# The batch loop written out on every engine: thirteen looped iterations become straight code

### What is the reference?

```python
xn = _layernorm(x)
# retention branch, 16 heads, masked with a decay per head
qk = einsum('bhsd,bhtd->bhst', rotary(q), rotary(k)) * mask
qk = qk / clip(abs(qk.sum(-1)), 1.0)
s = silu(g) * groupnorm(qk @ v) @ Wo + bo
# attention and a mixture of experts
attn = softmax(einsum('bshd,bthd->bhst', q, k) * scale)
X = xn + (attn @ v) @ wo
h2 = rmsnorm(X)
combine = top-2 of 8 experts by softmax(h2 @ router_w)
moe = swiglu(h2, shared) + sum_e combine[e] * swiglu(h2, expert e)
out = x + s * silu(X + moe)
```

### What was edited?

`iterations` is called by all five programs (SyncE, TensorE, VectorE, ScalarE, GpSimd). The loop over registers becomes a Python loop, so that iterations 2 to 14 are emitted thirteen times with numbers in place of register expressions. The work, its order on each engine and the waits are as before.

```diff
             iteration(0, True, False, False)
             iteration(1, True, True, False)
-            with eng.Fori(2, B - 1) as i:
+            for i in range(2, B - 1):
                 iteration(i, True, True, True)
             iteration(B - 1, True, True, True, last=True)
             iteration(B, False, True, True)
             iteration(B + 1, False, False, True)
```

### Where does the old version spend its time?

The page is one execution under the profiler, slowest core; times in us unless marked ns, Lnnn a source line. Parts: engine busy times, 40 slices in busy tenths (PEclk is TensorE's granted clock), DMA queues, the critical chain, the costliest instruction groups (busy, mean ns, idle before and its releaser), DMA issues.

```text
span 2596.6 us, 43899 instructions
## 1 busy us (share of the span) xinstructions
PE 2310.8 (89%) x14308; PEld 1208.6 (47%) x14308; DVE 1649.7 (64%) x2971; ACT 1018.1 (39%) x1634; POOL 769.0 (30%) x756
## 2 busy tenths in 40 slices
PE   4888999989899998899989899998999989899986
PEld 2445454454544445454454545445454444545442
DVE  5546676675766757576675766667576675767643
ACT  1243435343342434435344343434435344343431
POOL 0211323233332323333233332323323233332322
PEclk8577999898998989999898998999899898999989
DMA  5010211202021020201102021030201102020101
GB/s 156 2 57 12 72 37 47 63 23 77 20 71 39 24 88 16 85 20 55 55 22 81 17 81 32 23 87 19 81 20 59 51 22 81 17 86 22 39 28 38
DMA packets 94981, 124.92 MB, mean 48 GB/s; under 512 B 13984, under 2 KB 43424, under 8 KB 94752
## 3 DMA queue, kind: packets, MB, share of 16 engines
q1 hardware_dynamic: 76320, 88.26, 11.5%
q10 hardware_dynamic: 18432, 33.56, 4.5%
HBM read 82.71 MB, written 39.06 MB: 47 GB/s over the span
## 4 chain that ended last, share of the span: by engine, by line
PE 70%; DVE 14%; issue 12%; ACT 2%; POOL 1%; DVEq 1%; DMA 0%; ACTq 0%; POOLq 0%; SPq 0%
PE psum L512 64%; DVE mx L974 5%; PE psum L518 4%; DVE hid L1091 2%; PE psum L661 1%; POOL hid L1494 1%; ACT arena L1272 1%; DVE rsc L935 1%; DVE hid L1085 1%; ACT hid L1341 1%; DVE xn_b L1027 0%; ACT vt L1254 0%; DVE topi L1057 0%; DVE Y L1097 0%; DVE kd L917 0%
## 5 line engine op out<-in xcount | busy, mean ns | idle before, releaser
L1272 ACT ACTIVATE arena<-psum 128x1024 f32<-128x1024 f32 x512 | 525.2, 1026 | 858.6 <-PE psum L512 857.0
L974 DVE TENSOR_REDUCE mx<-psum 128x2 f32<-128x1024 f32 x512 | 623.2, 1217 | 191.7 <-PE psum L512 189.2
L1494 POOL TENSOR_TENSOR hid<-hid,wbc 128x512 f32<-128x512 f32 x256 | 340.5, 1330 | 955.1 <-DVE hid L1091 819.7
L935 DVE TENSOR_TENSOR rsc<-psum,causal 128x512 f32<-128x512 f32 x256 | 176.8, 691 | 312.8 <-PE psum L512 312.3
L512 PE MATMUL psum<-arena,vt 128*26 128x512 f32 x2048 | 315.0, 691 | 42.4 <-issue 40.1
L512 PE MATMUL psum<-akp,aqp 24*128 24x512 f32 x1024 | 314.7, 538 | 36.9 <-DVE mx L974 25.7
L1085 DVE SCALAR_TENSOR_TENSOR hid<-hid,psum 128x512 f32<-128x512 f32 x288 | 197.5, 686 | 213.8 <-ACT hid L1341 212.1
L512 PE MATMUL psum<-hid,w_down 128*128 128x512 f32 x576 | 329.8, 655 | 1.3 <-POOL hid L1494 1.3
L512 PE MATMUL psum<-qd,krm 32*128 32x128 f32 x2048 | 307.5, 293 | 7.2 <-ACT Us L1290 7.2
L512 PEld LDWEIGHTS psum<-qd,krm 32*128 32x128 f32 x2048 | 277.4, 200 | 48.3 <-issue 28.4
L1470 POOL TENSOR_TENSOR gn<-gn,neghalf 128x16 f32<-128x16 f32 x64 | 185.8, 2903 | 375.7 <-DVE gn L959 374.2
(11 more groups left out here) (178 smaller groups left out, 2904.9 us busy)
## 6 DMA issues: line engine op xcount, KB each, us to landing
wbc<-d_w ACTq DMA_DIRECT2D x128, 256.0 KB, 3.4
aqp<-d_aq SPq DMA_DIRECT2D x256, 48.0 KB
akp<-d_ak SPq DMA_DIRECT2D x256, 48.0 KB
d_aq<-aq_hi SPq DMA_DIRECT2D x32, 256.0 KB, 2.9
d_ak<-ak_hi SPq DMA_DIRECT2D x32, 256.0 KB, 3.6
x_in<-in_x SPq DMA_DIRECT2D x16, 256.0 KB, 2.9
d_aq<-aq_lo SPq DMA_DIRECT2D x16, 256.0 KB, 3.1
d_ak<-ak_lo SPq DMA_DIRECT2D x16, 256.0 KB, 3.9
```

The costliest lines, as they stand in the source:

```text
L935: v.tensor_tensor(rsc[:, h % 2, :].rearrange(cs, c=NT), bankof(use).rearrange(cs, c=NT), causal[:].unsqueeze(1).to_broadcast([P, NT, P]), ...
L974: v.tensor_reduce(mx[:, i, h:h + 2], pair(use), AX_X, ALU.max).then_inc(*read(use))
L1272: a.activation(PT[:, k:k + 2, :], pair(use), ACT.Exp).then_inc(*read(use))
L1494: p.tensor_tensor(t, t, wbc[:, e % WB, :], ALU.mult).then_inc(hidw.sem, 1)
```

### How long did it take before?

| what | value |
|---|---|
| time, median of 3 runs | 2609.54 us (2594.69 to 2610.86) |
| time of the profiled execution | 2598.37 us |
| its span | 2596.6 us |
| TensorE matmul (PE) busy | 2310.8 us (89%) |
| VectorE (DVE) busy | 1649.7 us (64%) |
| ScalarE (ACT) busy | 1018.1 us (39%) |
| GpSimd (POOL) busy | 769.0 us (30%) |
| mean granted TensorE clock | 0.922 |
| chain that ended last, by engine | PE 70%, DVE 14%, issue 12% |
| instruction fetch, queues q8 and q14 | 149 packets of 2.44 MB together, 80 of 0.66 MB |

### Faster or slower?

Faster: a run takes 3.4% less time than it did.

| | before | written out |
|---|---|---|
| time, median | 2603.03 us (4 runs, 2594.69 to 2610.86) | 2512.43 us (4 runs, 2510.38 to 2526.85) |
| span of the profiled execution | 2596.6 us | 2510.2 us |
| TensorE matmul busy | 2310.8 us | 2268.7 us |
| TensorE idle in front of "issue" | 40.1 us, 12 times | none |
| mean granted TensorE clock | 0.922 | 0.939 |

The ratio is 0.966, 95% interval [0.961, 0.972]: the kernel is faster by 3.4%. The page of the kernel after: busy time by engine.

A forecast was written before the change was run, and what follows sets the result against it. TensorE, with 89% of the span, was taken to bound the kernel. Twelve jumps back at 8 us (mean about 8.3) gave 96 us saved, register arithmetic nothing: 2510 us predicted, range 2490 to 2545.

The forecast's parts named there:

- A jump is a hole of 3 to 4 us on TensorE: At the loop's jumps back, TensorE stands 3.04, 3.33 and 3.55 us in "issue"; straight code has no such hole.
- The hole also costs clock: Behind a jump, the same 43 matmuls are busy 13.53 or 9.33 us, against 7.70 at full clock in written-out code.
- the bad form: Jump back with matmuls behind it at granted clock 0.59, costing 8.9 us; most jumps were taken to be such.
- the mild one: Jump back with matmuls behind it at granted clock 0.87, costing 5.0 us.
- its mean of 8.3 us a jump: Mean cost of a jump back, from nine periods of 154.8 us against a clean iteration of about 146.5 us.
- the term: The twelve jumps back between loop passes, priced at 8 us each, 96 us saved.
- the upper part of its range: Of 2490 to 2545 us: jumps whose slow clock returns elsewhere once TensorE no longer rests.
- a clean iteration of 146.5 us: Loop iteration left once the jump's cost is taken off, about 146.5 us for both forms of jump.
- Register arithmetic was given nothing: Address and count arithmetic in registers goes too, priced at nothing because it runs on engines that wait for TensorE anyway.
- That clean looped and written-out iterations take the same time: Clean periods of looped and written-out iterations agree, given as support for pricing register arithmetic at nothing.
- The rival: Thirteen times the code outruns instruction fetch: two holes per iteration, about 100 us more, 2710 us; slower by over 1% 0.03.

### Why was the prediction right, and where it was not?

The forecast was 2510 us (2490 to 2545); the kernel went from 2603.0 to 2512.4 us.

**The cause.** The twelve jumps back of the loop are what cost the time. With the register arithmetic kept in twelve iterations but one jump left of twelve, the kernel took 2510.7 us; with five jumps left, 2549.5 us; with all twelve, 2608 us. Where one jump was left, the iteration that begins with it took 155.7 us, its neighbours 146.5 and 146.9.

**A jump is a hole of 3 to 4 us on TensorE.** So forecast from the chain of waits, and so it was: before, TensorE stood 40.1 us in twelve holes of "issue" (time in which it waited for nothing that the profile shows); written out, in none. The Trainium skill (Runtime: NRT & Kernel Launch, "Instruction fetch mechanics") says that prefetch of instructions is sequential and that a taken branch whose target isn't held makes the engine stand until the page has been fetched. The traces agree as far as they show: TensorE has no such hole where code runs straight on, into the loop, out of it or anywhere in the written-out kernel, and one at every jump back, of 3.0 us and more. That the hole is the fetch itself is argued from this, not shown; the trace names no cause for "issue". The Trainium skill (Advanced Engine Details and Errata, "Control Flow Timing") gives about 108 ns to a compare-and-branch; against a hole of 3.3 us the branch alone would not make it, though no run here times a branch by itself.

**The hole also costs clock.** So forecast, with 8.9 us for a jump in the bad form and 5.0 in the mild one, hole and slow matmuls together. Shown apart from the jump: with twelve holes of 1.7 us on average put into the written-out kernel, no branch near them, iterations 2 to 14 took 52.9 us longer, of which 20.3 are the holes and 32.0 the same matmuls at a worse clock. Behind one hole 41 matmuls took 12.3 us at 0.52 of the clock, behind another 7.1 us at full clock. In the change itself the thirteen iterations lose 40.1 us of holes and, in sum, 40.4 us of matmul busy time (1838.8 against 1798.4). The gain in clock at the seams is larger than that sum: seven iterations without the later fall have 136.3 us of matmul busy time each, and thirteen like them would have 66.7 us less than before. Per jump that is 3.3 us of hole and about 5.5 us of clock.

**The sum.** The forecast priced each of the twelve jumps at 8 us, 96 us in all, and had no other term; from the start of 2609.5 us that gives 2513.5, and the forecast of 2510 goes by its mean of 8.3 us a jump. In the profiled executions the thirteen iterations gave 85.4 us. Thirteen good iterations with constants would take 13 x 146.0 = 1898 us; before they took 2007.4, that is 109 us more. Twelve jump iterations of 155.2 us against the 146.5 of good iterations with registers are 104 us, so the term was short by 8 us, at 8.7 us a jump. About 5 us are the registers and the mix of slightly shorter and longer good iterations. Against that stand 24 us which were not in the sum: six of the thirteen written-out iterations take 149 to 150 us, since TensorE's clock falls to about half in the part where it waits in turn for VectorE's maxima and the router. The prediction knew this only as the upper part of its range (jumps whose slow clock returns elsewhere once TensorE no longer rests). The step that missed is this one, that a clean iteration of 146.5 us would be had thirteen times; the terms come to 104 + 5 - 24 = 85 us, not 96. That 2510 lies beside 2512 is in part luck. The profiled execution of the kernel before was one of its quicker ones (2598.4 us): the medians differ by 90.6 us (2603.0, 4 runs), and by 96 us if the before is the 2608.4 us that thirteen further runs gave, so a term too small and a cost left out happened to meet. The falls vary: with two passes of the loop no iteration took 149 or 150 us, and that kernel was as fast in spite of its jump and its registers.

**Register arithmetic was given nothing.** Nearly right: 0.3 to 0.4 us an iteration, 4 to 5 us in all. The reason given, that the arithmetic runs on engines that wait for TensorE anyway, does not cover TensorE's own program, which works out the counts that it waits for in registers too; there as well it measured this little. That clean looped and written-out iterations take the same time was stated without a row; they measured 146.8 and 146.5 us.

**It was taken as TensorE's jump alone.** The forecast read only TensorE's holes. With TensorE alone written out the kernel took 2537.2 us: 25 of the 96 us between 2608 and 2512 need the other engines too. VectorE's own holes of 3.3 us and more (41.0 us in twelve) come to show as soon as TensorE no longer stands: TensorE waits 18.9 us longer for VectorE's maxima. With the four others written out and TensorE in the loop it took 2631.6 us, 0.7% slower than before, so their jumps cost nothing beside TensorE's; TensorE's holes were then 4.6 us on average instead of 3.3. The reason for that growth stays open.

**The rival.** The prediction's way to the other side, that thirteen times the code would outrun instruction fetch, with two holes in every iteration and 2710 us, did not come about: TensorE has not one "issue" hole, and the instruction queues moved fewer packets than before (180 against 229).

### What carries over to other kernels?

In a kernel whose busiest engine sets the time, look at the chain of waits at the seam between two passes of a loop: an "issue" hole there, beside none where the same code runs straight on, prices a jump, and the granted clock behind it gives the rest of the price, here more than the hole itself (5.5 us against 3.3). Two passes with six iterations in the body were as fast as writing out all thirteen (2511 against 2512 us), so here it is the number of jumps that has to go, not the registers, and on the engines that feed TensorE as well as on TensorE (2537 us with TensorE alone written out). When holes go, look for where the clock falls next before summing the whole of it as gain.

### What did the hardware show that was not expected?

- A hole of 1.5 us on TensorE can be followed by 12 us at half its clock, and one of 1.4 us at the same place in a later iteration by full clock. The length of the hole alone does not decide: two holes of 1.41 us had 0.60 and 1.00 of the clock in the first 16 us of their iterations, and one of 2.12 us had 0.89.
- The written-out kernel settles into iterations of 150.1, 150.1, 150.1, 150.3 and 150.1 us at the end, each with its clock fall at the same part, after eight that take 144.9 to 149.1 us. The loop of TensorE alone settles in the same manner, at 160.3 to 160.4 us. A repeating program can lock into a good or a bad form, which may also be why runs of one kernel differ by 10 to 15 us; that link was not tested.
- The price of a jump on TensorE is not one number: 3.0 to 3.7 us in the kernel before, 3.3 with six iterations in the body, 3.6 to 4.2 with two, all engines jumping each time, and 3.0 to 5.6 when TensorE jumps alone.
